# A four-layer graph network: both scatters of edges move 128 rows per indirect DMA in place of 125

### What is the reference?

```python
edge_index = jnp.stack([src, dst])
h = jnp.maximum(_layernorm(x), 0.0)
x = x + L0(h, edge_index, edge_attr_16, ...)   # segment_sum(relu(h[src] + edge_attr @ We + be), dst), then an MLP
h = jnp.maximum(_layernorm(x), 0.0)
x = x + L1(h, edge_weight, src, dst)           # 10 steps: 0.9 * segment_sum(h[s] * wn[:, None], d) + 0.1 * feat
h = jnp.maximum(_layernorm(x), 0.0)
x = x + L2(h, edge_index, edge_attr_3, ...)    # 3 layers of attention: messages from xi = h[dst], xj = h[src], summed by dst
h = jnp.maximum(_layernorm(x), 0.0)
x = x + L3(h, edge_index, ...)                 # silu(bn([x_i, x_j - x_i] @ W)), summed by src
```

### What was edited?

The tiles that hold the scattered rows and their places get 128 partitions in place of 125, and both DRAM tensors get 3 x 400 further rows behind the last tile (from row NOWHERE on). An iota fills all places with numbers; VectorE then overwrites those of partitions 0 to 124, so that partitions 125 to 127 keep places of their own behind the last tile. What fills the stage writes partitions 0 to 124; the two copies into `stage_at` and the indirect DMAs now span 128. What reads the DRAM tensors reads the first NOWHERE rows.

```diff
+NOWHERE = 128 * T
-        rows_dst = nc.dram_tensor("rows_dst", [128 * T, C], F32).ap()
-        rows_src = nc.dram_tensor("rows_src", [128 * T, C2], F32).ap()
+        rows_dst = nc.dram_tensor("rows_dst", [NOWHERE + (128 - EP) * EJ, C], F32).ap()
+        rows_src = nc.dram_tensor("rows_src", [NOWHERE + (128 - EP) * EJ, C2], F32).ap()
...
-        pos_src = sb("pos_src", [EP, EJ], I32)
-        stage = sb("stage", [EP, 2, SG, C])
-        stage_at = sb("stage_at", [EP, 2, SG], I32)
+        pos_src = sb("pos_src", [128, EJ], I32)
+        stage = sb("stage", [128, 2, SG, C])
+        stage_at = sb("stage_at", [128, 2, SG], I32)
...
-        pos_dst = carve([EP, EJ], I32)
+        pos_dst = carve([128, EJ], I32)
...
+            for places in (pos_dst, pos_src[:]):
+                nc.gpsimd.iota(places, [[128 - EP, EJ]], base=NOWHERE - EP, channel_multiplier=1)
...
-                            nc.gpsimd.tensor_copy(stage[:, h, :, lo_c].bitcast(I32), part[:, js])
+                            nc.gpsimd.tensor_copy(stage[0:EP, h, :, lo_c].bitcast(I32), part[:, js])
...
-                    nc.vector.scalar_tensor_tensor(to[:, js], pos_c, float(T), tq, ALU.mult, ALU.add).then_inc(placed, 1)
+                    nc.vector.scalar_tensor_tensor(to[0:EP, js], pos_c, float(T), tq, ALU.mult, ALU.add).then_inc(placed, 1)
...
-                nc.scalar.copy(stage[:, h, :, 0:DA], at16[:, js, :])
+                nc.scalar.copy(stage[0:EP, h, :, 0:DA], at16[:, js, :])
...
```

More of the change, by code:

```diff
@@ L569, in _ @@
             sp.wait_ge(consts, 2)
-            by_part = rows_dst.rearrange("(p t) c -> p t c", p=128)
+            by_part = rows_dst[0:NOWHERE].rearrange("(p t) c -> p t c", p=128)
             for i in range(8):
@@ L584, in _ @@
                 n = T // 4
-                sp.dma_start(rows_src.rearrange("(p t) c -> p t c", p=128)[:, i * n:(i + 1) * n, :], fill2).then_inc(src_filled, 16)
+                sp.dma_start(rows_src[0:NOWHERE].rearrange("(p t) c -> p t c", p=128)[:, i * n:(i + 1) * n, :], fill2).then_inc(src_filled, 16)
             for m in range(NC_, 2 * NC_):
@@ L617, in stream @@
             def stream(ep, frm, to):
-                view = frm.rearrange("(p t) c -> p t c", p=128)
+                view = frm[0:NOWHERE].rearrange("(p t) c -> p t c", p=128)
                 with sp.Fori(0, NB) as i:
@@ L708, in prepare @@
                         if hi_c is None and lo_c == other:
-                            nc.gpsimd.tensor_copy(stage[:, h, :, lo_c].bitcast(I32), part[:, js])
+                            nc.gpsimd.tensor_copy(stage[0:EP, h, :, lo_c].bitcast(I32), part[:, js])
                         elif hi_c is None:
-                            nc.gpsimd.tensor_copy(stage[:, h, :, lo_c], part[:, js])
+                            nc.gpsimd.tensor_copy(stage[0:EP, h, :, lo_c], part[:, js])
                         else:
-                            nc.gpsimd.tensor_copy(stage[:, h, :, lo_c:hi_c], part[:, js, 0:hi_c - lo_c])
+                            nc.gpsimd.tensor_copy(stage[0:EP, h, :, lo_c:hi_c], part[:, js, 0:hi_c - lo_c])
                     nc.gpsimd.tensor_copy(stage_at[:, h, :], places[:, js]).then_inc(staged, 1)
@@ L1339, in stage_rows @@
                     a.wait_ge(scattered[h], q // 2 * (16 * SG))
-                nc.scalar.copy(stage[:, h, :, 0:DA], at16[:, js, :])
[L1341 to L1344, removed]
+                nc.scalar.copy(stage[0:EP, h, :, 0:DA], at16[:, js, :])
+                nc.scalar.copy(stage[0:EP, h, :, C_ATT3:C_ATT3 + DB], at3[:, js, :])
+                nc.scalar.copy(stage[0:EP, h, :, C_W], wgt[:, js])
+                nc.scalar.copy(stage[0:EP, h, :, C_KEY], lo[:, 1, js])
+                nc.scalar.copy(stage[0:EP, h, :, C_OTHER].bitcast(I32), key_i[:, 0, js]).then_inc(staged, 1)
             a.wait_ge(at_loaded, 16 * 2)
```

### What did one profiled run look like?

The page is one execution under the profiler, slowest core; times in us unless marked ns, Lnnn a source line. Parts: engine busy times, 40 slices in busy tenths (PEclk is TensorE's granted clock), DMA queues, the critical chain, the costliest instruction groups (busy, mean ns, idle before and its releaser), DMA issues.

```text
span 4684.3 us, 80461 instructions
## 1 busy us (share of the span) xinstructions
PE 3242.5 (69%) x20001; PEld 2162.0 (46%) x20012; DVE 2761.7 (59%) x9435; ACT 936.9 (20%) x3266; POOL 3221.9 (69%) x3058
## 2 busy tenths in 40 slices
PE   1231007888788899999777786788867787656666
PEld 1230003444444333333366665666656666545554
DVE  7962008877776211111278887788876888765554
ACT  0000002333332000000022222222222222212121
POOL 2887768888888888870057775577755777547776
PEclk9999999999998999999979998799987999855555
DMA  4311122333336999999722223222232222311112
GB/s 144 106 34 16 9 54 66 81 80 76 81 80 151 331 361 345 362 348 360 265 63 62 62 63 45 62 61 62 63 46 60 62 61 62 47 25 28 28 28 30
DMA packets 293562, 511.57 MB, mean 109 GB/s; under 512 B 169174, under 2 KB 207203, under 8 KB 291962
## 3 DMA queue, kind: packets, MB, share of 16 engines
q1 hardware_dynamic: 118407, 353.77, 21.2%
q0 software_dynamic: 92160, 115.72, 12.9%
q10 hardware_dynamic: 82800, 40.01, 3.0%
HBM read 449.40 MB, written 58.97 MB: 109 GB/s over the span
## 4 chain that ended last, share of the span: by engine, by line
POOL 49%; PE 22%; issue 18%; DMA 4%; DVE 4%; ACT 1%; SPq 1%; POOLq 0%; another core or an unknown queue 0%; DVEq 0%; ACTq 0%
POOL arena L760 39%; PE ps L1485 20%; POOL rows_dst L745 10%; DMA arena<-table,arena 2%; DMA arena<-rows_dst 1%; PE ps L1663 1%; DMA arena<-in_edge_attr_dram 1%; PE ps L1625 1%; ACT arena L1421 0%; DVE nodes L814 0%; DVE nodes L809 0%; DVE nodes L808 0%; DVE mean L806 0%; DVE var L810 0%
## 5 line engine op out<-in xcount | busy, mean ns | idle before, releaser
L760 POOL DMA_INDIRECT arena<-table,arena x2080 | 2225.7, 1070 | 1125.6 <-issue 624.3
L1485 PE MATMUL ps<-arena 128*128 128x96 f32 (+3 forms) x9176 | 1488.2, 339 | 588.5 <-DVE arena L1106 242.4
L1485 PEld LDWEIGHTS ps<-arena 128*128 128x128 f32 (+3 forms) x9176 | 1036.1, 197 | 1014.2 <-issue 635.4
L1485 PE MATMUL ps<-arena,nodes 125*64 125x500 f32 (+3 forms) x3504 | 703.4, 543 | 41.7 <-DVEq L1179 16.6
L745 POOL DMA_INDIRECT rows_dst<-stage,arena x400 | 484.6, 1212 | 196.2 <-issue 121.6
L1088 DVE TENSOR_SCALAR arena<-iota_row_b,arena 128x128 f32<-128x128 bf16 x2080 | 589.4, 302 | 0.0
L718 POOL DMA_INDIRECT rows_src<-stage,stage_at x400 | 481.6, 1204 | 117.1 <-issue 107.6
L1100 DVE TENSOR_TENSOR arena<-ps,arena 128x256 f32<-128x256 f32 x416 | 176.4, 424 | 513.9 <-DMA arena<-table,arena 498.8
L1485 PEld LDWEIGHTS ps<-arena,nodes 125*64 125x64 f32 (+1 forms) x3504 | 266.9, 137 | 434.6 <-issue 413.1
L1087 DVE TENSOR_SCALAR arena<-iota_row_b,arena 128x128 bf16<-128x128 bf16 x1664 | 455.2, 275 | 7.1 <-PE ps L1485 4.5
L1189 DVE TENSOR_TENSOR nodes<-nodes,ps 125x256 f32 (+1 forms) x70 | 27.5, 393 | 648.0 <-PE ps L1663 648.0
(11 more groups left out here) (281 smaller groups left out, 3569.8 us busy)
## 6 DMA issues: line engine op xcount, KB each, us to landing
arena<-dense SPq DMA_DIRECT2D x360, 750.0 KB, 7.0
dense<-arena ACTq DMA_DIRECT2D x150, 250.0 KB
arena<-table,arena POOLq DMA_INDIRECT x2080
arena<-rows_dst SPq DMA_DIRECT2D x208, 96.0 KB
arena<-pair_rows SPq DMA_DIRECT2D x12, 976.6 KB
arena<-dense SPq DMA_DIRECT2D x6, 1750.0 KB, 18.7
rows_dst<-stage,arena POOLq DMA_INDIRECT x400
rows_src<-stage,stage_at POOLq DMA_INDIRECT x400
```

What stands on the lines that cost most here:

```text
L760: nc.gpsimd.indirect_dma_start(rows[:, u, k, 0:width], None, frm, bass.IndirectOffsetOnAxis(ap=p[:, c, j, c_other:c_other + 1].bitcast(I32 ...
L1485: return nc.tensor.matmul(to, lhsT, rhs, start=start, stop=stop, skip_group_check=True)
```

### How fast was the old version?

| | |
|---|---|
| time, median of 3 (lowest to highest) | 4690.56 us (4690.0 to 4694.96) |
| profiled execution: its own time, its span | 4686.09 us, 4684.3 us |
| TensorE busy | 3242.5 us (69%) |
| VectorE busy | 2761.7 us (59%) |
| ScalarE busy | 936.9 us (20%) |
| GpSimd busy | 3221.9 us (69%) |
| chain that ended last, by engine | GpSimd 49%, TensorE 22%, issue 18%, DMA 4%, VectorE 4% |
| chain that ended last, by line | gathers L760 39%, matmuls L1485 20%, scatter to rows_dst L745 10% |
| scatters to rows_dst, L745 | 400, 484.6 us busy, 196.2 us idle before them |
| scatters to rows_src, L718 | 400, 481.6 us busy, 117.1 us idle before them |
| gathers, L760 | 2080, 2225.7 us busy, 1125.6 us idle before them |

### What happened to the run time?

New time over old: 0.9808, so faster.

The changed kernel takes 4608.95 us (median of 8 runs, 4594.74 to 4617.1); the kernel before, over 8 runs, takes 4695.74 us (4690.0 to 4706.89). The ratio is 0.9808, with a 95% interval of 0.9792 to 0.9824: 86.8 us less.

The account below looks back on a forecast made before the run. GpSimd, issuing 400 scatters by destination before layer 0, was taken as the early bound. Saving 0.241 us on each gives 96 us: 4690.6 - 96 = 4594 us, predicted between 4580 and 4635 us.

Parts of the forecast that it names:

- The path: Before layer 0: GpSimd issues 400 scatters by destination at one pace, nothing else holds them, their cost reaches the end in full.
- The bytes don't set the cost: Scatters at 125 rows: 1188 ns with 24 elements per row, 1190 ns with 4, so bytes don't set it.
- The price of the count: Scatters by destination: 241 ns over a gather is the price of an uneven row count; 128 rows save 96 us.
- The gaps stay: Between scatters by destination: the 0.30 us gap before each stays; at 1.25 us each, 400 take 501 us.
- Uneven: Count of 125 rows per scatter, called uneven against 128 per gather; held to cost 241 ns each.
- The second scatter is worth nothing: Scatter by source, beside layer 1: should shrink as much, to no profit, as GpSimd idles after it.
- The other side: Rival: 241 ns belong to scattering; three more rows add 29 ns each, 11 us, 4702 us; slower by over 0.2%: 0.09.

### Why was the prediction right, and where it missed?

The main cause: the 400 scatters by destination stand alone on the path from 80 us to the start of layer 0, and each fell from 1188 to 962 ns on GpSimd. By the sizes of the packets, 125 rows are dealt to 5 of the 16 DMA engines, 25 rows each, and 128 rows to all 16, 8 rows each. With the 128 rows in this scatter alone the kernel took 4601.88 us, against 4692.12 us before.

- *The path.* It was said that GpSimd issues these scatters back to back, that nothing else holds them, and that layer 0 waits for the last of them. This was right. The last scatter starts at 599.23 us in place of 685.37, the first gather of layer 0 at 617.09 us in place of 703.95, and those 86.9 us account for the 86.8 us by which the medians differ (4695.74 and 4608.95 us; the interval of the ratio allows 83 to 98 us). That they agree to 0.1 us is luck, as layer 0 behind them lasted between 767 and 786 us in four traces.
- *The bytes don't set the cost.* This was read from 1188 ns for rows of 24 elements beside 1190 ns for rows of 4, and it held: at 128 rows both take 962 ns. The Trainium skill fits it (page Perfetto Trace Analysis, section DMA Instruction — SWDGE (GPSIMD)): what the profile shows of such an instruction ends when its descriptors are made, not when the data has moved. The traces agree in that rows of 96 B and of 16 B cost the same.
- *The price of the count.* The prediction took the 241 ns between a scatter of 125 rows (1188 ns) and a gather of 128 (947 ns) as the price of an uneven count of rows, all of it to be gained: 400 x 0.241 = 96 us. From the trace before this was a guess: every scatter there moved 125 rows and every gather 128, so the count could not be told from scattering as such. It came out: in a kernel whose gathers moved several counts of rows in turn, those of 125 took 1205 ns and those of 128 beside them 967 ns. The term was mis-sized: the scatter fell by 226 ns, to 962 ns and not to 947. The other 15 ns are not the count's, and no run tells what they are; that is 6 us over 400 scatters.
- *The gaps stay.* Nearly: the idle time between the scatters rose from 121.6 to 125.4 us. These 3.8 us and the 6 us above make up the difference between the 96 us forecast and the 87 us measured, and layer 0 started at 617.09 us and not near 608. The 501 us forecast for the 400 scatters (400 x 1.25 would be 500) went by the median of one and left out the longer ones: the mean is 985 ns beside a median of 962, and from the first to the end of the last they took 519.5 us. The other 5 us between 4594 and 4609 us are the kernel before itself, whose median over 8 runs is 4695.74 us and not 4690.56.
- *"Uneven" was too loose a word.* Even counts can be dear: in a kernel whose scatters moved nine counts of rows, those of 124 rows took 1312 ns and of 122 rows 1657 ns, those of 126 took 980 and of 112 took 936 ns. The share of one engine decides: 31, 61, 9 and 7 rows. From 8 rows (958 ns) to 61 (1657 ns) a row of a share costs 699 / 53 = 13.2 ns, which gives 958 + 17 x 13.2 = 1182 ns for 25 rows, measured 1181. At 31 rows the same line gives 1261 ns, and 1312 were measured; why is open.
- *The second scatter is worth nothing.* This was right. With 128 rows in the scatter by source alone, each of its instructions was 231 ns shorter (1190 to 959 ns) and the kernel took 4693.23 us against 4692.12 us, a ratio of 1.000 (0.9981 to 1.0019). It runs beside layer 1, where TensorE is busy for 283 of 300 us and the DMA engines for a share of 0.97 (1900 to 2200 us), and in the trace before GpSimd does nothing from its end at 2097.2 us until the next gather at 2369.7 us.
- *The other side*, by which scattering itself costs the 241 ns and three more rows make it dearer, named 4702 us; the fall to 962 ns at 128 rows ruled it out.

### What carries over to other kernels?

Where GpSimd issues indirect DMAs back to back, choose a count of rows that all 16 DMA engines can share evenly, and fill up with rows that go nowhere: 128 rows cost 226 ns less than 125 here. Look at the packet sizes to see how the rows were dealt, and at the path before counting the gain: 231 ns on each of 400 further scatters beside a busy TensorE gave nothing. Take the worth of such a change from the medians of several runs: two single traces put it at 68 us, the medians at 87 us.

### What did the runs show of the hardware that was not expected?

- A scatter of fewer rows can cost GpSimd more: 122 rows 1657 ns, 128 rows 958 ns, 64 rows still 897 ns. Halving the rows from 128 to 64, both over 16 engines, saves 61 of 958 ns; between these counts nearly all of the cost doesn't go by the rows.
- Where fewer than 16 engines get rows there are packets for the others all the same, of 4 B for each row of a share: 11 packets of 100 B beside 5 of 2400 B for 125 rows, 12 of 124 B beside 4 of 2976 B for 124 rows. Rows added to the scatter made the traffic of these DMAs smaller: 114.97 MB against 115.72 MB.
- In the traces of four kernels the same gathers of layer 0 take GpSimd between 640 and 658 us, and the layer lasts 767 to 786 us with them.
